# Scores over 128 contracted rows, parts of q and k made once and repeated by the transfers, and another order of work

**Profiler page.** How to read it: one execution, slowest core, us unless ns; L and a number is a source line. 1 busy time by engine, 2 the same in 40 slices (tenths; PEclk the granted TensorE clock), 3 DMA queues, 4 the chain that set the end, 5 groups by cost and what they waited for, 6 DMA issues and landing times.

```text
span 135.6 us, 2408 instructions; the slowest of 8 cores (134.0 to 135.6 us)
## 1 busy us (share of the span) xinstructions
PE 107.7 (79%) x776; PEld 56.3 (42%) x776; DVE 112.3 (83%) x234; ACT 87.1 (64%) x175; POOL 88.0 (65%) x95
## 2 busy tenths in 40 slices
PE   0099597989689879599999999999989947396352
PEld 0086362657223224145544475443534623142230
DVE  0759986698898999997799999998878867999921
ACT  4156697367597468835998699989799623414130
POOL 7623889446969839999916887496787785066000
PEclk9999965558965899968999999999999999757975
DMA  4799980290433720248040210000000010001011
GB/s 83 196 325 220 260 330 22 51 193 4 135 97 67 171 83 33 60 119 178 4 115 10 79 45 0 4 0 6 5 2 0 0 44 0 0 0 39 0 39 39
DMA packets 11282, 10.36 MB, mean 76 GB/s; under 512 B 1275, under 2 KB 9595, under 8 KB 11271
## 3 DMA queue, kind: packets, MB, share of 16 engines
q1 hardware_dynamic: 11127, 10.22, 28.4%
q10 hardware_dynamic: 144, 0.00, 0.1%
HBM read 7.21 MB, written 2.88 MB: 74 GB/s over the span
## 4 chain that ended last, share of the span: by engine, by line
PE 50%; DVE 21%; ACT 7%; DMA 7%; issue 6%; POOL 5%; SPq 2%; POOLq 0%; DVEq 0%
PE ps L612 10%; PE ps L598 9%; PE ps L583 8%; DVE nm L992 8%; PE ps L734 5%; PE ps L661 4%; DMA c_in<-in_ctx 4%; PE ps L752 3%; DMA k_stack<-parts_scratch 3%; PE ps L703 3%; PE ps L764 2%; ACT probs L808 2%; DVE w_anchor L1158 2%; DVE w_inv L1150 1%; ACT parts_sb L906 1%
## 5 line engine op out<-in xcount | busy, mean ns | idle before, releaser
L992 DVE TENSOR_REDUCE nm<-ps 128x2 f32<-128x512 f32 x64 | 41.3, 683 | 6.3 <-PE ps L583 6.0
L808 ACT ACTIVATE probs<-ps 128x512 f32<-128x512 f32 x64 | 36.0, 605 | 9.2 <-PE ps L598 8.9
L583 PE MATMUL ps<-k_stack,q_stack 96*128 96x256 bf16 x128 | 26.7, 309 | 5.5 <-DVE nm L992 4.8
L598 PE MATMUL ps<-q_stack,k_stack 99*128 99x512 bf16 x64 | 23.5, 406 | 1.5 <-ACT probs L808 1.0
L612 PE MATMUL ps<-probs,v_sb 128*32 128x256 f32 x256 | 19.2, 408 | 0.0
L583 PEld LDWEIGHTS ps<-k_stack,q_stack 96*128 96x128 bf16 x128 | 10.8, 104 | 19.2 <-DVE nm L992 10.4
L1326 POOL TENSOR_TENSOR w_r<-w_raw,w_anchor 128x1024 bf16<-128x1024 f32 x6 | 12.8, 2132 | 3.2 <-DVE w_raw L424 3.2
L1331 POOL TENSOR_TENSOR w_q<-w_r,w_pow 128x1024 bf16<-128x1024 bf16 x6 | 11.8, 1977 | 3.4 <-DVE w_r L1161 3.4
L1317 POOL TENSOR_TENSOR w_raw<-w_raw,w_inv 128x1024 f32<-128x1024 f32 x6 | 12.4, 2073 | 0.5 <-DVE w_inv L1150 0.3
L598 PEld LDWEIGHTS ps<-q_stack,k_stack 99*128 99x128 bf16 x64 | 6.2, 99 | 11.4 <-ACT probs L808 7.2
L447 POOL TENSOR_TENSOR y<-inter,inv 128x512 f32<-128x512 f32 x6 | 6.2, 1047 | 5.0 <-DVE inv L1080 5.0
(11 more groups left out here) (109 smaller groups left out, 225.5 us busy)
## 6 DMA issues: line engine op xcount, KB each, us to landing
parts_scratch<-parts_sb SPq DMA_DIRECT2D x12, 192.0 KB, 3.5
q_stack<-parts_scratch SPq DMA_DIRECT2D x12, 96.0 KB
k_stack<-parts_scratch SPq DMA_DIRECT2D x6, 192.0 KB
w_raw<-in_w_gate SPq DMA_DIRECT2D x2, 512.0 KB, 8.7
w_raw<-in_w_up SPq DMA_DIRECT2D x2, 512.0 KB, 11.2
w_raw<-in_w_down SPq DMA_DIRECT2D x2, 512.0 KB, 11.0
x_in<-in_x SPq DMA_DIRECT2D x4, 128.0 KB, 4.9
c_in<-in_ctx SPq DMA_DIRECT2D x4, 128.0 KB, 4.9
```

Of the source, the lines that this page charges most:

```text
L583: mm = nc.tensor.matmul(ps[:, S_BANK + hh, qt * T:(qt + 1) * T], q_stack[0:STACK_ROWS, slot, hh, tile, qt * P:(qt + 1) * P], k_stack[0:STA ...
L598: nc.tensor.matmul(ps[:, T_BANK + kt, :], k_stack[0:SHIFT_ROWS, slot, tile, kt * P:(kt + 1) * P], q_stack[0:SHIFT_ROWS, slot, :, tile, :], ...
L808: nc.scalar.activation(probs[:, (n // 4) % 2, (n // 2) % 2, n % 2, :], ps[:, T_BANK + n % 2, :], ACT.Exp, scale=HD ** -0.5).then_inc(s_exp, 1)
L992: nc.vector.tensor_reduce(nm[:, b, NM.index("maximum"), at:at + NQ], ps[:, S_BANK + n % 2, :].rearrange("p (q k) -> p q k", q=NQ), AX.X, A ...
```

**Old kernel.**

| what | value |
|---|---|
| time, median of 3 runs | 137.58 us (137.37 to 137.71) |
| the profiled execution's own time | 137.4 us |
| its span on the slowest core | 135.6 us (all cores: 134.0 to 135.6) |
| TensorE busy (matmul) | 107.7 us, 79% |
| VectorE busy | 112.3 us, 83% |
| ScalarE busy | 87.1 us, 64% |
| GpSimd busy | 88.0 us, 65% |
| mean granted TensorE clock, slowest core | 0.867 of full |
| chain that ended last | PE 50%, DVE 21%, ACT 7%, DMA 7%, issue 6%, POOL 5% |

**Task.**

```python
def attention(x, c):                     # x layer-normed; Wq, Wk, Wv, Wo are 64x64
    q, k, v = proj(Wq, bq, x), proj(Wk, bk, c), proj(Wv, bv, c)
    q, k = rope(q, 4), rope(k, 4)        # per head, 8 dims, 256 positions
    p = softmax(q @ k.T / sqrt(8))
    return proj(Wo, bo, p @ v)
x = x + attention(layernorm(x), ctx)     # (64, 64, 256) float32
x = x + ffn(layernorm(x))                # gate, up: 1024x256; down: 256x1024
# ffn: activations quantised to blocks of 32 with 3-bit fractions, weights with 1-bit
# fractions, down(silu(gate) * up)
```

**Change tried.** Four things are changed at once.

- Both score products contract over all 128 rows. Rows 96 (or 99) to 127 of the stacks are set to zero ahead of time; three of the rows of q's stack are filled later with minus the maximum, and before the first score product that uses such a slot again, those rows are copied back from zero rows.
- For pairs 1 to 3 each part of q and k is made once in SBUF (3 parts instead of 6 rows for each of q and k). The stores to the scratch repeat them: 6 stores per pair, with the high part read repeatedly, instead of 4. The scratch's layout is changed, and the reads of a stack gather from it.
- The mean is subtracted directly; the small operations that made minus the mean go. The clearing of the q stacks moves from VectorE to GpSimd, and two clearings on VectorE are added at the very start.
- All of the step table is new (303 steps before, 306 after). Of it only a few stages are shown.

```diff
--- before.py
+++ after.py
@@ -39,13 +39,15 @@
 
 
 PARTS, PRODUCTS = 3, 6
-Q_HIGH, Q_MIDDLE = slice(2, 5), slice(1, 6, 4)
-K_HIGH, K_MIDDLE = slice(6, 9), slice(9, 12, 2)
-HIGH, MIDDLE, LOW = slice(2, 7, 4), slice(1, 10, 8), slice(0, 11, 10)
 Q, K = 0, 1
-
-
-ROWS_OF = {Q: (slice(2, 5), slice(1, 6, 4), slice(0, 1)), K: (slice(0, 3), slice(3, 6, 2), slice(4, 5))}
+LOW, MIDDLE, HIGH = range(PARTS)
+
+
+ROWS_OF = {Q: {HIGH: slice(2, 5), MIDDLE: slice(1, 6, 4), LOW: slice(0, 1)},
+           K: {HIGH: slice(0, 3), MIDDLE: slice(4, 6), LOW: slice(3, 4)}}
+
+
+RUNS = {Q: ((0, LOW, 3), (3, HIGH, 2), (5, MIDDLE, 1)), K: ((0, HIGH, 3), (3, LOW, 2), (5, MIDDLE, 1))}
 HEAD_ROWS = HD * PRODUCTS
...
-    "parts_out": (60, 91, 126),
-    "stacks": (74, 79, 106, 117, 141, 158),
-    "load_max": (69, 88, 112, 134, 151, 165, 187, 200),
-    "store": (243, 277, 289, 302),
+    "parts_out": (60, 95, 128),
+    "stacks": (75, 80, 106, 118, 141, 161),
...
-    "load_ones": (67,),
-    "project_first": (16, 18, 20, 24),
-    "select": (33, 37, 45, 54),
-    "select_own_dims": (15, 16, 17, 18, 19, 20, 21, 22, 23),
-    "evacuate_first": (24, 25, 27, 28),
-    "stack_first": (37, 39, 41, 43, 49, 51, 56, 58),
-    "sum_own_dims": (15,),
-    "clear": (11,),
-    "fill": (5, 7, 8, 10),
+    "load_ones": (16,),
+    "project_first": (16, 18, 24, 27),
+    "select": (37, 40, 47, 52),
+    "select_own_dims": (22, 23, 24, 25, 27, 28, 29, 32, 33),
+    "evacuate_first": (18, 21, 30, 31),
+    "stack_first": (40, 42, 44, 46, 49, 51, 56, 57),
+    "sum_own_dims": (13,),
+    "fill": (5, 15, 16, 18, 30),
 }
-STEPS = 303
+STEPS = 306
...
@@ -248,7 +248,7 @@
         qk_sin = sb("qk_sin", [P, 2, T])
         qk = sb("qk", [P, 2, T])
         qk_rest = sb("qk_rest", [P, 2, T])
-        parts = sb("parts_sb", [P, 2, 2 * PRODUCTS, T], BF16)
+        parts = sb("parts_sb", [P, 2, 2, PARTS, T], BF16)
         q_stack = sb("q_stack", [P, SLOTS, 2, TILES, T], BF16)
         k_stack = sb("k_stack", [P, SLOTS, TILES, T], BF16)
         v_sb = sb("v_sb", [P, 2, NQ, 2 * HEADS, 32])
...
@@ -461,8 +462,8 @@
                 eng.wait_ge(by_pool, m + 1)
 
         def wait_parts(eng, p):
-            eng.wait_ge(s_high, 2 * p)
-            eng.wait_ge(s_mid, 2 * p)
+            eng.wait_ge(s_high, p)
+            eng.wait_ge(s_mid, p)
             eng.wait_ge(s_low[p], 1)
 
         def first_bank(w):
...
@@ -487,6 +488,7 @@
             def load_ones():
 
                 sp.wait_ge(s_one, 1)
+                sp.wait_ge(s_kclear, 1)
                 sp.dma_start(k_stack[STACK_ROWS:SHIFT_ROWS].rearrange("r s a t -> r s (a t)"),
                              ones[0:PARTS, :].rearrange("r (o t) -> r o t", o=1)
                              .to_broadcast([PARTS, SLOTS, TILES * T])).then_inc(s_ones, 16)
...
@@ -498,28 +500,40 @@
                 sp.dma_start(chunk(w_raw, c).rearrange("p (n h) -> p n h", n=n // 2),
                              half.rearrange("(n p) h -> p n h", p=P)).then_inc(s_wraw[c], 16)
 
+            def stored(p, w):
+
+                planes = scratch[p - 1].rearrange("r c a t -> (r c a t)").rearrange("(w q c t) -> w q c t", w=2, q=P, t=T)
+                return planes[w]
+
             def parts_out(p):
 
                 wait_parts(sp, p)
-                for tile in range(TILES):
-                    sp.dma_start(scratch[p - 1, :, :, tile, :],
-                                 parts[TILE_ROWS * tile:TILE_ROWS * (tile + 1), p % 2, :, :]
-                                 ).then_inc(s_scr[p - 1], 16)
+                for w in (Q, K):
+                    for row, part, n in RUNS[w]:
+                        if part == HIGH:
+                            src = parts[:, p % 2, w, HIGH:HIGH + 1, :].to_broadcast([P, n, T])
+                        else:
+                            src = parts[:, p % 2, w, part:part + n, :]
+                        sp.dma_start(stored(p, w)[:, row:row + n, :], src).then_inc(s_scr[p - 1], 16)
 
             def load_stack(p, b):
                 n = 2 * p + b
+                slot = n % SLOTS
                 if n < SLOTS:
                     sp.wait_ge(s_clear, 1)
                 else:
+                    sp.wait_ge(s_qclear, 1)
                     sp.wait_ge(s_st, 8 * (n - SLOTS) + 8)
-                sp.wait_ge(s_scr[p - 1], 16 * TILES)
+                    sp.dma_start(q_stack[STACK_ROWS:SHIFT_ROWS, slot], q_stack[SHIFT_ROWS:SHIFT_ROWS + PARTS, slot]
+                                 ).then_inc(s_stk[n - 2], 16)
+                sp.wait_ge(s_scr[p - 1], 16 * 6)
+                own = [stored(p, w).rearrange("(a e) c t -> e c a t", a=TILES) for w in (Q, K)]
                 for hh in range(2):
                     at = 2 * HD * b + HD * hh
-                    sp.dma_start(q_stack[HEAD_ROWS * hh:HEAD_ROWS * (hh + 1), n % SLOTS, hh, :, :],
-                                 scratch[p - 1, at:at + HD, 0:PRODUCTS, :, :]).then_inc(s_stk[n - 2], 16)
-                sp.dma_start(k_stack[0:STACK_ROWS, n % SLOTS, :, :],
-                             scratch[p - 1, 2 * HD * b:2 * HD * (b + 1), PRODUCTS:2 * PRODUCTS, :, :]
-                             ).then_inc(s_stk[n - 2], 16)
+                    sp.dma_start(q_stack[HEAD_ROWS * hh:HEAD_ROWS * (hh + 1), slot, hh, :, :],
+                                 own[Q][at:at + HD]).then_inc(s_stk[n - 2], 16)
+                sp.dma_start(k_stack[0:STACK_ROWS, slot, :, :],
+                             own[K][2 * HD * b:2 * HD * (b + 1)]).then_inc(s_stk[n - 2], 16)
 
             def load_max_rows(p, b):
 
...
@@ -573,16 +587,19 @@
 
                 batch, tile, hh = n // 8, (n % 8) // 2, n % 2
                 slot = batch % SLOTS
+                if n == 0:
+                    pe.wait_ge(s_qclear, 1)
+                    pe.wait_ge(s_ones, 16)
                 if batch < 2 and hh == 0:
                     pe.wait_ge(s_qst, n // 2 + 1)
                     pe.wait_ge(s_kst, n // 2 + 1)
                 elif n % 8 == 0:
-                    pe.wait_ge(s_stk[batch - 2], 48)
+                    pe.wait_ge(s_stk[batch - 2], 48 if batch < SLOTS else 64)
                 wait(pe, s_max, n - 1)
                 for qt in range(NQ):
                     mm = nc.tensor.matmul(ps[:, S_BANK + hh, qt * T:(qt + 1) * T],
-                                          q_stack[0:STACK_ROWS, slot, hh, tile, qt * P:(qt + 1) * P],
-                                          k_stack[0:STACK_ROWS, slot, tile, :], start=True, stop=True)
+                                          q_stack[:, slot, hh, tile, qt * P:(qt + 1) * P],
+                                          k_stack[:, slot, tile, :], start=True, stop=True)
                 mm.then_inc(s_s, 1)
 
             def scores_t(n):
...
@@ -592,11 +609,10 @@
                 if n % 8 == 0:
                     pe.wait_ge(s_mxl[batch], 16)
                 if n == 0:
-                    pe.wait_ge(s_ones, 16)
                     pe.wait_ge(s_qst, 2 * TILES)
                 wait(pe, s_exp, n - 1)
-                nc.tensor.matmul(ps[:, T_BANK + kt, :], k_stack[0:SHIFT_ROWS, slot, tile, kt * P:(kt + 1) * P],
-                                 q_stack[0:SHIFT_ROWS, slot, :, tile, :], start=True, stop=True).then_inc(s_st, 1)
+                nc.tensor.matmul(ps[:, T_BANK + kt, :], k_stack[:, slot, tile, kt * P:(kt + 1) * P],
+                                 q_stack[:, slot, :, tile, :], start=True, stop=True).then_inc(s_st, 1)
 
             def pv(quad, kt):
 
...
@@ -892,23 +908,18 @@
                                          ps[:, M0 + i // 2, (i % 2) * T:(i % 2 + 1) * T], ACT.Identity,
                                          bias=bias_sb[:, i:i + 1]).then_inc(s_qke, 1)
 
-            def repeated(src, n):
-                return src.rearrange("p (o t) -> p o t", o=1).to_broadcast([P, n, T])
-
             def high_part(p):
                 act.wait_ge(s_rope[p], 1)
                 if p == 2:
                     act.wait_ge(s_qsel, 2 * TILES)
                     act.wait_ge(s_ksel, 2 * TILES)
                 elif p > 2:
-                    act.wait_ge(s_scr[p - 3], 16 * TILES)
-                for w, to in ((Q, Q_HIGH), (K, K_HIGH)):
-                    nc.scalar.copy(parts[:, p % 2, to], repeated(qk[:, w, :], 3)).then_inc(s_high, 1)
+                    act.wait_ge(s_scr[p - 3], 16 * 6)
+                nc.scalar.copy(parts[:, p % 2, :, HIGH, :], qk[:, :, :]).then_inc(s_high, 1)
 
             def middle_part(p):
                 act.wait_ge(s_rest[p], 1)
-                for w, to in ((Q, Q_MIDDLE), (K, K_MIDDLE)):
-                    nc.scalar.copy(parts[:, p % 2, to], repeated(qk_rest[:, w, :], 2)).then_inc(s_mid, 1)
+                nc.scalar.copy(parts[:, p % 2, :, MIDDLE, :], qk_rest[:, :, :]).then_inc(s_mid, 1)
 
             def gate(p, n):
 
...
@@ -981,7 +992,6 @@
 
             def ln1_scales(p):
                 dve.wait_ge(s_mv1, p + 1)
```

(157 more changed lines are left out.)

47 lines of the change are left out of this document (2 added, 45 removed), and 24 rows, old and new, of the table AT.

**Predicted.** TensorE bounds 75 to 110 us and VectorE 46 to 57; VectorE's idle time limits earlier gains. Clock -1.1, copies -0.9 and loads +0.4 sum to -1.6 us, giving 136.0 us, range 132.9 to 138.8.

**Outcome.** Faster: a run takes 1.4% less time than it did.

The changed kernel takes 135.91 us (median; before in the same comparison 137.58 us): ratio 0.9856, 95% interval 0.9823 to 0.9889, so about 1.4% faster. That is clear of noise and small: 1.7 us between the two medians, 2.0 by the ratio. Its profiled execution has spans of 132.5 to 133.6 us, where the kernel before had 134.0 to 135.6.

A forecast was written before the change was run, and what follows sets the result against it.

The forecast's parts named there:

- What can move lies before 75 us.: Before 75 us, where TensorE's clock falls in four stretches, time can be won; from 75 to 110 us nothing.
- More rows cost nothing by themselves: TensorE's score products: contracting over 128 rows instead of 96 costs little by itself; 96 rows take 274 ns at full clock.
- Fuller matmuls keep the clock up: TensorE before 75 us: if 128-row products hold the granted clock, the 96-row matmul's rise to 421 ns would not occur.
- The price of the clock, a third of VectorE's idle 3.3 us, 1.1 us: Four low-clock stretches before 75 us: VectorE's 3.3 us idle bounds the return; a third counted, 1.1 us won.
- the reason why nothing could be won from 46 to 57 us: From 46 to 57 us VectorE is busy all 11 us with work it keeps, so no gain was counted there.
- Copies on ScalarE, 0.9 us back, less 0.4 us for scattered loads: ScalarE's shorter part copies return 0.9 us on the last-ending chain; stack loads in 512-byte pieces may cost 0.4 us.
- The feared growth of the loads: The 4.25 us stack load on the chain at 68.5 us may grow with 512-byte pieces, costing 0.4 us.
- VectorE's eight tiny negations of the mean, counted as nothing: Removing VectorE's eight tiny negations was counted as worth nothing.
- The new order, counted as nothing: The new step table got no term in the sum; the slower case also had it give nothing.
- The strongest way to the other side, late stacks and 139.7 us,: Clock falls as before; late stacks before TensorE's full stage lose 3 us, copies return 0.9: 139.7 us; slower overall 0.21.

**Why the prediction held as a sum and not in its terms.**

The main causes of the measured gain (137.58 to 135.91 us) are two that pull against each other. Contracting over 128 rows won 2.8 us (137.79 to 135.0 us with it alone; 3.2 us were lost when it alone was taken out of the changed kernel), because it keeps TensorE's granted clock up. Subtracting the mean on GpSimd lost 3.65 us (136.02 against 132.37 us with addition, all else equal). Shorter copies with repeated transfers won about 1.6, and the new order with the clearing on GpSimd about 1.0, which is less sure. The forecast of 136.0 us met 135.91 by luck: a loss that it did not see cancelled gains that it priced too low, 1.6 us in all where everything but the subtraction won 5.2 (137.54 to 132.37).

- **"What can move lies before 75 us."** This missed part of it. The gain of the rows starts there, and so does the loss by the subtraction: 1.4 us by 66 us, where the first pair's second layer norm gets its input. But the subtraction also delays each second layer norm, at 75, 101 and 111 us on the chain of the changed kernel, and the last output comes 3.0 us later than with addition.
- **More rows cost nothing by themselves: right.** The row product took 274 ns with 96 rows and 273 with 128, the transposed one 381 and 379. The Trainium skill, "TensorE: Matmul & The Clock Gate", section Why this matters for your kernels, says a single product over 32 rows takes the same time as one over 128; the trace agrees for 96 and 128 rows.
- **Fuller matmuls keep the clock up: right in direction, and shown.** Taking only the rows back from the changed kernel brought a second fall of the clock on all eight cores (0.84 from 46 to 57 us on the slowest, 1.00 with the rows) and 139.12 us, 2.3% more. The instructions and their order were the same, so what lifted the clock was the rows. The Trainium skill, "TensorE: Matmul & The Clock Gate", Part 1: The HAM clock gate, says that the gate is set by "how busy the PE has been recently". In this case the time with a matmul running does not tell the two kernels apart: from 46 to 57 us it was 9.88 of 11 us at a clock of 0.84, and 10.01 at 1.00.
- **The price of the clock, a third of VectorE's idle 3.3 us, 1.1 us: too small; 2.8 us measured.** The term that was mis-sized is the third, taken because the selection products keep their 32 rows. The 3.3 us themselves, VectorE's idle time in the four stretches of low clock, were not exceeded. But the reason why nothing could be won from 46 to 57 us, that VectorE was busy with work it keeps, did not hold. Its busy time there was 11 of 11 us, yet one w_anchor and one w_inv took 2130 and 2114 ns, where their medians over the kernel are 425 and 177, beside GpSimd operations of about 2 us. With 128 rows alone they took 411 and 182 ns in that stretch, and VectorE did 14 maxima instead of 12. The Trainium skill, "GPSIMD Engine Reference", § 1 Specifications, says that GpSimd's SBUF interfaces are shared with VectorE, with contention when VectorE's instruction is in a 2-port mode or has two SBUF inputs; durations five to twelve times their median fit that, though no run here took that wait away by itself. A fall of the clock also reaches further than its own stretch: with the rows taken out of the changed kernel, the slowest core was 2.0 us late after its fall at 52 us, and a VectorE product that had taken 1.22 us then took 2.13.
- **Copies on ScalarE, 0.9 us back, less 0.4 us for scattered loads: right in direction, too small.** With the repeated copies the kernel took 134.0 us, with single copies and repeated transfers 132.37, both with the mean added and the new order: 1.6 us by the medians, 0.9 by the ratios to the kernel before, whose intervals overlap. The cores' mean span parts them clearly, 131.1 to 131.5 us in the four executions of the one and 129.7 to 129.9 in those of the other; so the gain is real and its size 0.9 to 1.6 us. ScalarE's busy time is 4.3 us less (88.2 and 83.9). The feared growth of the loads did not come: the k stack lands a median 4.3 us after its issue, where one such load took 4.25 us on the chain of the kernel before, a store of 192 KB lands after 2.3 instead of 3.5, and the loads' issue takes 444 ns instead of 581.
- **VectorE's eight tiny negations of the mean, counted as nothing: this is the step that failed worst.** What took their place was not priced: GpSimd subtracts the mean where it added minus the mean. On GpSimd a 128x256 operation took 553 ns as (x + a) * b and 1227 ns as (x - a) * b, eight times per core, 5.4 us of GpSimd's time. Copying the mean to a column of its own and still subtracting left it at 1222 to 1225 ns and the kernel at 136.02 us; adding the negated mean gave 132.37. So the operation is the cause.
- **The new order, counted as nothing.** With 128 rows, the repeated copies and the mean added, it was worth 1.0 us (135.0 to 134.0, with the clearing moved to GpSimd, and without an interval). With the whole change under the old table the kernel took 138.46 us, 2.5 more than under the new. Yet six of its eight cores ended at 130.1 to 132.1 us, ahead of every core of the changed kernel (132.5 to 133.6), and only two at 135.9 and 136.5. So what the new order did here was not to make the typical core faster, but to bring the cores close together, and the slowest is the metric. The two late cores lost 1.0 us at 38 to 39 us, when a VectorE product took 2.23 us and not 1.23 beside one of GpSimd, and only then did their clock fall a second time. Whether the old table would do so with the mean added was not tried.
- **The strongest way to the other side, late stacks and 139.7 us,** did not come: the stores and loads landed earlier, and the clock did not fall as before.

**What to carry to other kernels.**

Padding the contraction with zero rows from 96 up to 128 cost no TensorE time here (274 and 273 ns) and held the clock up; check every core's clock, since the slowest core sets the time. A busy engine is not a bound until the durations of its small operations are compared with their median. When an edit swaps one operation for an equal one, such as an addition for a subtraction on GpSimd, time that operation first: here the swap that saved eight tiny VectorE operations gave back 3.65 of the 5.2 us that the rest had won.

**What the hardware showed that was not expected.**

- GpSimd's two-step tensor_scalar on 128x256 f32: add then multiply 553 to 559 ns, subtract then multiply 1222 to 1228 ns (medians), the latter both with the mean in the pair that bn_aggr writes and with it in a column of its own.
- With the same matmuls in the same order, the cores' mean granted clocks are 0.908 to 0.956 where the score products contract 128 rows, and 0.888 to 0.919 where they contract 96 and 99 (one profiled execution of each).
- Cores of one execution with the same instructions end up 6.4 us apart (130.1 and 136.5 us). The two late ones are those where, of two products that VectorE and GpSimd start within 0.06 us of each other, VectorE's took 2.23 us and GpSimd's 1.15; on the other six VectorE's took 1.23 and GpSimd's 2.18 to 2.24.
